# Routing by scans, weights computed beside the sends, and normalised rows written straight into the rows to send

**Profile.** The page is one execution under the profiler, slowest core; times in us unless marked ns, Lnnn a source line. Parts: engine busy times, 40 slices in busy tenths (PEclk is TensorE's granted clock), DMA queues, the critical chain, the costliest instruction groups (busy, mean ns, idle before and its releaser), DMA issues. The chain is left out here.

```text
span 1710.9 us, 41528 instructions
## 1 busy us (share of the span) xinstructions
PE 1256.8 (73%) x14170; PEld 1021.0 (60%) x14170; DVE 1040.0 (61%) x2557; ACT 818.9 (48%) x2300; POOL 550.3 (32%) x710
## 2 busy tenths in 40 slices
PE   4998996674999077650571999995079289999878
PEld 3886775454999066540461788874079256666646
DVE  5786774442555656642246688865035579999733
ACT  2554443323666056420340555542046169999843
POOL 3221210573445035405451333320634132222100
PEclk8999995787999578855785899995579679999979
DMA  6109500111221320001224100000121310000001
GB/s 202 33 21 165 92 2 1 35 49 56 64 64 53 101 96 16 1 1 37 73 65 141 52 14 13 12 2 1 45 60 58 111 30 12 10 12 10 2 13 37
DMA packets 100758, 79.48 MB, mean 46 GB/s; under 512 B 11504, under 2 KB 94448, under 8 KB 99696
## 3 DMA queue, kind: packets, MB, share of 16 engines
q1 hardware_dynamic: 91632, 58.86, 13.6%
q0 software_dynamic: 8960, 18.43, 3.2%
HBM read 46.71 MB, written 30.55 MB: 45 GB/s over the span
## 5 line engine op out<-in xcount | busy, mean ns | idle before, releaser
L269 ACT ACTIVATE big<-bankS 128x1024 f32<-128x1024 f32 x128 | 131.0, 1023 | 187.4 <-PE bankS L336 187.4
L1342 POOL DMA_INDIRECT outputs<-big,places x152 | 147.7, 971 | 182.6 <-DVE big L1375 179.3
L1392 ACT ACTIVATE key_on<-bankS,b 128x128 f32<-128x128 f32 x528 | 152.9, 368 | 105.2 <-PE bankS L1410 104.1
L1355 DVE COPY big<-w_big 128x512 f32 (+1 forms) x152 | 60.2, 396 | 214.0 <-PEq L1271 93.5
L185 DVE TENSOR_REDUCE xnT<-bankS 128x8 f32<-128x1024 f32 x128 | 156.4, 1222 | 33.1 <-PE bankS L329 33.0
L1410 PE MATMUL bankS<-key_on,big 128*128 128x128 f32 x1056 | 154.8, 289 | 15.1 <-issue 6.7
L329 PE MATMUL bankS<-kz,two 32*128 32x256 f32 x1024 | 153.6, 419 | 9.4 <-ACT two L298 5.1
L1404 PE MATMUL bankT<-ident,big 128*128 128x128 f32 x152 | 43.6, 291 | 153.2 <-DMA big<-rows_in 152.5
L550 ACT ACTIVATE big<-big,top 128x128 f32<-128x128 f32 x512 | 152.8, 389 | 2.6 <-DVE top L473 2.6
L1410 PEld LDWEIGHTS bankS<-key_on,big 128*128 128x128 f32 x1056 | 136.3, 200 | 27.2 <-issue 18.6
L336 PE MATMUL bankS<-two 32*128 32x256 f32 x1024 | 147.8, 406 | 2.8 <-issue 1.7
(11 more groups left out here) (294 smaller groups left out, 3182.3 us busy)
## 6 DMA issues: line engine op xcount, KB each, us to landing
big<-rows_in SPq DMA_DIRECT2D x38, 258.0 KB, 2.7
big<-outputs SPq DMA_DIRECT2D x16, 512.0 KB, 4.0
rows_in<-key_neg SPq DMA_DIRECT2D x5, 1548.0 KB, 15.7
ctxT<-in_ctxT SPq DMA_DIRECT2D x96, 64.0 KB, 1.8
w_big<-in_w SPq DMA_DIRECT2D x2, 2304.0 KB, 11.2
w_big<-in_w SPq DMA_DIRECT2D x2, 2048.0 KB, 10.4
outputs<-big,places POOLq DMA_INDIRECT x152
rows_in<-key_neg SPq DMA_DIRECT2D x2, 1032.0 KB, 19.9
```

The source lines that it names most:

```text
L269: nc.scalar.activation(B.probsT[n % 2][:, pair * 1024:(pair + 1) * 1024], ST[:], ACT.Exp).then_inc(expd, 1)
L1342: nc.gpsimd.indirect_dma_start(core.outputs, bass.IndirectOffsetOnAxis(ap=core.places[:, t:t + 1], axis=0), X.y[:, t % 8 * D:(t % 8 + 1) * ...
L1392: last = nc.scalar.activation(X.hT[t.in8 % 4][:, k * P:(k + 1) * P], S[t.slot][:, k * P:(k + 1) * P], w.act, bias=w.b1[:, bass.ds(e * C + ...
```

**Starting point.**

| what | us |
|---|---|
| median of 3 runs (lowest 1711.69, highest 1715.15) | 1712.12 |
| the profiled execution: its own time / its span | 1712.66 / 1710.9 |
| TensorE busy (73% of the span) | 1256.8 |
| VectorE busy (61%) | 1040.0 |
| ScalarE busy (48%) | 818.9 |
| GpSimd busy (32%) | 550.3 |
| layer 0: first VectorE operation of `route` / first send | 290.07 / 313.07 |
| layer 1: the same | 761.37 / 781.29 |
| layer 2: the same | 1182.30 / 1202.98 |
| one `route` operation on 256 elements, mean | 0.42 |
| the same with elements in a permuted order (line 1205), mean | 0.62 |
| end of layer 0's dense stage: last VectorE operation / last send | about 377.7 / 396.6 |

**Computes.**

```python
x = x + tanh(g_xattn[l]) * attention_l(layernorm(x), ctx, ctx, ...)
x = x + tanh(g_ffn[l]) * feed_forward_l(layernorm(x), ...)

# layer 0: two experts and a shared one
scores = sigmoid(xf @ Wg.T + bg + bias)
top_scores, top_idx = top_k(scores, 2)
combined = einsum('td,te->td' over chosen experts, expert_out, weights)
return shared + combined

# layers 1 and 2: one expert
probs = softmax(tokens @ router)
expert, max_prob = argmax(probs), max(probs)
# layer 2 only
pos = cumsum(onehot, axis=0)[token, expert] - 1
kept = pos < C                      # C = 768
y = expert_out[expert] * (max_prob * kept)
```

**Modification.**

- `norm_and_route`: for the routed layers VectorE writes the normalised rows into `xn_all`, the array that is sent (129 columns per row, the last one being the row's number), and TensorE reads them there. ScalarE's copy into `xn_all` is gone, in layer 0 also its second copy of the turned rows. The quads are unrolled instead of partly in a loop.
- `route`: the arrays inside are kept by expert and then tile. The choice is made on the logits (layers 1, 2) with a fused operation. The running counts over tiles are one `tensor_tensor_scan` instead of five doubling steps, the tiles per expert come from a rounding, and their ends from a second scan. TensorE's matmul of counts comes first and has a semaphore of its own.
- `weigh_and_count` is new: the weights, the capacity test and the expert of each tile, run by VectorE in the block of the sends (in layer 0 ahead of VectorE's loop of the dense stage).
- The first numbering of rows runs on GpSimd inside `route`.
- The arrays of `route` lie in `key_on` instead of `big`.

```diff
+    def normed(q, j):
+        if routed:
+            return tile_of(core.xn_all, q.n * B4 + j, RW)[:, 0:D]
+        return core.quad_xn[q.slot][:, j * D:(j + 1) * D]
+    def turned(q):
+        return tile_of(core.xnT, q.n, W) if dense else core.quad_xnT[q.slot][:]
...
-        for c in range(4):
+        for c in range(NBLK):
             step(Batch(0, c))
-        with eng.Fori(0, (NBLK - 4) // 2) as i:
-            step(Batch(i, 4))
-            step(Batch(i, 5))
...
-                wait(dve, xnT_ready, q.n - 1)
-                if routed:
-                    wait(dve, xn_kept, q.n - 1)
+                if not routed:
+                    wait(dve, xnT_ready, q.n - 1)
                 for j in range(B4):
                     n = q.n * B4 + j
-                    last = nc.vector.tensor_scalar(core.quad_xn[q.slot][:, j * D:(j + 1) * D], tile_of(core.x, n), tile_of(core.mean, n, 1),
+                    last = nc.vector.tensor_scalar(normed(q, j), tile_of(core.x, n), tile_of(core.mean, n, 1),
...
-                if routed:
+                if not dense:
                     wait(act, logit_ready, q.n - 1)
-                    nc.scalar.activation(core.quad_xnT[q.slot][:], T[q.slot][:], ACT.Copy).then_inc(xnT_out, 1)
-                if dense:
-                    nc.scalar.activation(tile_of(core.xnT, q.n, W), T[q.slot][:], ACT.Copy).then_inc(xnT_out, 1)
-                if routed:
-                    nc.scalar.activation(tile_of(core.xn_all, q.n, B4 * RW).rearrange("p (j c) -> p j c", c=RW)[:, :, 0:D],
-                                         core.quad_xn[q.slot][:].rearrange("p (j d) -> p j d", d=D), ACT.Copy).then_inc(xn_kept, 1)
...
+            def first_of_largest(out, values, exponent):
+                link(nc.vector.tensor_reduce(out=R.top[:], in_=by_tile(values), op=ALU.max, axis=AX))
+                last = nc.vector.tensor_tensor(by_tile(R.gap), by_tile(values), row(R.top), ALU.subtract)
+                if exponent:
+                    last.then_inc(act_in, 1)
+                    dve.wait_ge(act_in, 1)
+                else:
+                    link(last)
+                link(nc.vector.scalar_tensor_tensor(out=R.mark[:], in0=R.gap[:], scalar=0.0, in1=core.countdown[:], op0=ALU.is_equal, op1=ALU.mult))
+                link(nc.vector.tensor_reduce(out=R.best[:], in_=by_tile(R.mark), op=ALU.max, axis=AX))
+                link(nc.vector.tensor_tensor(tile_first(out), by_tile(R.mark), row(R.best), ALU.is_equal))
             if two:
                 dve.wait_ge(act_out, 1)
-                first_of_largest(R.one, R.prob, R.top, R.mark, R.best)
-                link(nc.vector.tensor_scalar(R.left[:], R.one[:], -1.0, 1.0, ALU.mult, ALU.add))
-                link(nc.vector.tensor_tensor(R.left[:], R.prob[:], R.left[:], ALU.mult))
-                link(nc.vector.tensor_tensor(R.left[:], R.left[:], R.one[:], ALU.subtract))
-                first_of_largest(R.other, R.left, R.top, R.mark, R.best)
-                link(nc.vector.tensor_tensor(R.chosen[:], R.one[:], R.other[:], ALU.add))
+                first_of_largest(R.one, R.prob, False)
+                link(nc.vector.scalar_tensor_tensor(out=by_tile(R.left), in0=tile_first(R.one), scalar=-2.0, in1=by_tile(R.prob), op0=ALU.mult, op1=ALU.add))
+                first_of_largest(R.other, R.left, False)
+                nc.vector.tensor_tensor(R.chosen[:], R.one[:], R.other[:], ALU.add).then_inc(rank_in, 1)
             else:
-                link(nc.vector.tensor_reduce(out=R.top[:], in_=v3(core.logits), op=ALU.max, axis=AX))
-                nc.vector.tensor_tensor(v3(R.left), v3(core.logits), row(R.top), ALU.subtract).then_inc(act_in, 1)
-                dve.wait_ge(act_out, 1)
-                link(nc.vector.tensor_reduce(out=R.best[:], in_=v3(R.prob), op=ALU.add, axis=AX))
-                link(nc.vector.reciprocal(R.top[:], R.best[:]))
-                link(nc.vector.tensor_tensor(v3(R.prob), v3(R.prob), row(R.top), ALU.mult))
-                first_of_largest(R.one, R.prob, R.top, R.mark, R.best)
-                link(nc.vector.tensor_copy(R.chosen[:], R.one[:]))
-            nc.vector.engine_nop().then_inc(rank_in, 1)
+                first_of_largest(R.one, core.logits, True)
+                nc.vector.engine_nop().then_inc(rank_in, 1)
+            dve.wait_ge(count_ready, 1)
...
+            link(nc.vector.tensor_tensor_scan(R.mark[:], core.running[:], core.bankT[1][:, 0:N], 0.0, ALU.mult, ALU.add))
+            link(nc.vector.tensor_scalar(R.tiles[:], by_expert(R.mark)[:, :, NB - 1], 0.5 * P - 0.5, 1.0 / P, ALU.add, ALU.mult))
+            link(nc.vector.tensor_scalar(R.tiles[:], R.tiles[:], WHOLE, None, ALU.add))
+            link(nc.vector.tensor_scalar(R.tiles[:], R.tiles[:], -WHOLE, None, ALU.add))
+            link(nc.vector.tensor_tensor_scan(R.ends[:], core.ones[:, 0:E], R.tiles[:], 0.0, ALU.mult, ALU.add))
+            nc.vector.tensor_tensor(R.starts[:], R.ends[:], R.tiles[:], ALU.subtract).then_inc(chain, 1)
+            done[0] += 1
             dve.wait_ge(rank_ready, 1)
...
-            link(nc.vector.memset(R.two[:], 0.0))
-            link(nc.vector.tensor_copy(R.two[:, E:N], core.bankT[1][:, 0:N - E]))
-            a, b = R.two, R.mark
-            for shift in (1, 2, 4, 8, 16):
-                k = shift * E
-                nc.vector.tensor_copy(b[:, 0:k], a[:, 0:k]).then_inc(chain, 1)
-                done[0] += 1
-                link(nc.vector.tensor_tensor(b[:, k:N], a[:, k:N], a[:, 0:N - k], ALU.add))
-                a, b = b, a
-            link(nc.vector.tensor_tensor(R.count[:], a[:, N - E:N], core.bankT[1][:, N - E:N], ALU.add))
-            link(nc.vector.tensor_tensor(v3(b).rearrange("p n e -> p e n"), R.count[:].rearrange("p (e o) -> p e o", o=1).to_broadcast([P, E, NB]),
-                                         core.tile_start[:].rearrange("p (n e) -> p e n", e=E), ALU.is_gt))
-            link(nc.vector.tensor_reduce(out=R.tiles[:], in_=v3(b).rearrange("p n e -> p e n"), op=ALU.add, axis=AX))
-            c, d = R.tiles, R.scan[0]
-            for k, other in ((1, R.scan[0]), (2, R.scan[1]), (4, R.scan[0])):
-                nc.vector.tensor_copy(other[:, 0:k], c[:, 0:k]).then_inc(chain, 1)
-                done[0] += 1
-                link(nc.vector.tensor_tensor(other[:, k:E], c[:, k:E], c[:, 0:E - k], ALU.add))
-                c = other
-            ends = c
-            link(nc.vector.tensor_tensor(R.starts[:], ends[:], R.tiles[:], ALU.subtract))
-            link(nc.vector.tensor_tensor(a[:], a[:], core.bankT[0][:, 0:N], ALU.add))
-            if capacity is not None:
-                link(nc.vector.tensor_scalar(R.left[:], a[:], float(capacity), None, ALU.is_le))
-                link(nc.vector.tensor_tensor(R.prob[:], R.prob[:], R.left[:], ALU.mult))
...
+            link(nc.vector.tensor_tensor(R.rank[:], R.mark[:], core.bankT[0][:, 0:N], ALU.add))
+            link(nc.vector.scalar_tensor_tensor(out=by_expert(R.gap if two else R.left), in0=R.starts[:].rearrange("p (e o) -> p e o", o=1).to_broadcast([P, E, NB]), scalar=float(P),
+                                                in1=by_expert(R.rank), op0=ALU.mult, op1=ALU.add))
+            place = R.gap if two else R.left
             for c, one in enumerate((R.one, R.other) if two else (R.one,)):
-                link(nc.vector.tensor_tensor(b[:], one[:], a[:], ALU.mult))
-                link(nc.vector.tensor_reduce(out=R.best[:], in_=v3(b), op=ALU.add, axis=AX))
+                link(nc.vector.tensor_tensor(R.mark[:], one[:], place[:], ALU.mult))
...
+                link(nc.vector.tensor_reduce(out=R.best[:], in_=tile_first(R.mark), op=ALU.add, axis=AX))
                 link(nc.vector.tensor_scalar(core.slots[c][:], R.best[:], -1.0, None, ALU.add))
-                link(nc.vector.tensor_tensor(b[:], one[:], R.prob[:], ALU.mult))
-                link(nc.vector.tensor_reduce(out=R.best[:], in_=v3(b), op=ALU.add, axis=AX))
-                link(nc.vector.tensor_scalar(core.weights[c][:], R.best[:], tg, None, ALU.mult))
-            i3 = core.tile_number[:].rearrange("p (i e) -> p i e", e=E)
-            link(nc.vector.tensor_tensor(core.tile_mark[:].rearrange("p (i e) -> p i e", e=E), i3,
-                                         ends[:].rearrange("p (o e) -> p o e", o=1).to_broadcast([P, TILES2, E]), ALU.is_ge))
-            link(nc.vector.tensor_reduce(out=core.tile_sum[:], in_=core.tile_mark[:].rearrange("p (i e) -> p i e", e=E), op=ALU.add, axis=AX))
-            link(nc.vector.tensor_scalar(core.tile_expert[:], core.tile_sum[:], float(E - 1), None, ALU.min))
...
+        @block.gpsimd
+        def _(pool):
+            number_rows(nc, core, 0).then_inc(core.numbered, 1)
+            core.numbered_before += 1
+            pool.wait_ge(core.numbered, core.numbered_before)
...
-            nc.tensor.matmul(core.bankT[0][:, 0:N], core.upper[:], R.chosen[:], start=True, stop=True)
```

(143 more changed lines are left out.)

6 lines of the change are left out of this document (removed).

**After the run.** Change in run time: -2.3%.

The kernel after took 1672.49 us (median of 4 runs, 1667.26 to 1675.22) beside 1711.9 us for the kernel before (4 runs, 1707.48 to 1715.15). The ratio is 0.9772, with a 95% interval of 0.9753 to 0.979: 39 us less, between 36 and 42. The two intervals don't meet, so each is narrower than the kernels really repeat from one set to the next; the two middles, 39.0 and 30.2 us, average to 34.6 us.

The account below looks back on a forecast made before the run. The prediction took each route's dependent VectorE chain, with nothing working beside it, as time of the kernel. Routes 32.5 plus norms 3.5 make 36 us off 1712.1, so 1676 us; it forecast 1677 us, between 1670 and 1686.

Parts of the forecast that it names:

- Layer 1's route: VectorE chain from layer 1's norm to the first send, 19.9 us: forecast 11 us less in all.
- Choosing the expert: Layer 1's route up to the wait for TensorE: eleven steps of about 0.46 us become five, about 3 us less.
- the wait for TensorE: Layer 1's route, gap of 2.31 us ahead of the memset: two matmuls become one, 1 us less.
- the counting: Layer 1's route, memset to slots, 7.8 us: one scan for a doubling sum, and short steps, 4.2 us: 3.6 less.
- The part behind the slots: Layer 1's route: weights and tile counts (3.0 us) go beside the sends, numbering (0.7) beside the chain: 3.5 us less.
- the numbering of the rows: Layer 1's route: 0.7 us that goes beside the chain, counted within the 3.5 us.
- Layer 2: Layer 2's route, the same chain as layer 1's with two capacity operations more: 12 us less.
- Layer 0: Layer 0's route: the second choice keeps its steps, but two sets of weights leave the chain: 9.5 us less.
- Layer 0's gain counts in full: Layer 0's dense stage: sends end it at 396.6, VectorE at about 377.7, so 4 us of weights fit the slack.
- The norms: Three norms: third block's 1.41 us wait for ScalarE's copy goes, TensorE bounds the rest: about 1.2 us each, 3.5 less.
- The rival, that the throttle answers shorter pauses with a lower mean clock: TensorE's 1256.8 us of work: 5% less clock adds 63 us, about 1739 us; slower given 0.02.

Follow-up runs that it names:

- the kernel after again: The kernel after, unedited, run in a second set beside the kernel before: 1676.77 us, ratio 0.9823 (0.9801 to 0.9845).

**Why the prediction was right, and where it was not.**

The prediction gave 1677 us, between 1670 and 1686, out of 32.5 us less from the routes and 3.5 from the norms. Two sets of runs gave 1672.49 and 1676.77 us for the kernel after, 39.0 and 30.2 us less than the kernel before of each. That one of them meets the forecast to the microsecond is luck: the two sets differ by more than that, and so do the kernels before in them.

The main cause is that the three routes, the stretches from a norm's last logits to the first send, became shorter while no other work of the kernel could go on beside them: 23.00, 19.92 and 20.68 us became 13.67, 8.77 and 8.77, 32.4 us less. With dead operations added that bring them back to 63.35 us in all, and everything else left new, the kernel took 1.0001 times the time before (0.9977 to 1.0024). With the new routing and the old norm it took 0.9806 times the time before (0.977 to 0.9842), 33.3 us less.

- *Layer 1's route, forecast at 11 us less:* 11.15. Choosing the expert gave 3.2 us of 3, the wait for TensorE 0.9 of 1, and the counting 4.0 of 3.6; in it the scan over 256 elements was taken as 0.8 us and took 0.69. The part behind the slots gave 3.1 us and not 3.5. There the numbering of the rows, 0.7 us on GpSimd, was to leave the chain and shorten it; it left, and gave 0.05 us, as the first send still comes 0.67 us into its block. The misses made up for each other.
- *Layer 2, forecast 12:* 11.9. *Layer 0, forecast 9.5:* 9.3.
- *Layer 0's gain counts in full, because the sends end the dense stage beside them:* so it was. From the first send to the end of the last it took 83.53 us before and 83.33 after, and VectorE, with 4.5 us of weights ahead of its loop, still ended 19.0 us before the last send did. With those weights put back ahead of the sends in all three layers, the routes took 11.6 us more, the stretches behind them were not shorter (596.4 us in all beside 596.3 and 597.5), and the ratio to the kernel before rose from 0.9772 or 0.9823 to 0.9873.
- *The norms, forecast at 1.2 us each for the wait of 1.41 us that VectorE had for ScalarE's copy:* this is the step that failed. The three norms gave 0.6, 0.0 and 0.2 us from TensorE's first transposes to the last logits. The wait was there, but by its rows TensorE, which bounds the norm at 2.45 us a quad, was at that time in the logits of the first quad and not waiting for VectorE. With copies and waits put back and the quads left unrolled, TensorE came to the third quad 3.55 us after its first beside 3.53, the three norms took 0.6 us more, and the kernel 1677.37 us beside 1676.77. (Three times 1.2 is also 3.6 and not 3.5.)
- *Not seen:* the unrolled quads shortened layer 3's norm, which has no logits and in which TensorE had stood idle for 0.5 us before each pair of quads in the loop, and 0.18 us unrolled. From TensorE's first transposes to the first dense matmul it took 11.14 us before, and 10.11 or, where the clock rose earlier, 9.67 after. The norms together gave 1.8 to 2.3 us and not 3.5, and the larger half in the layer for which nothing was forecast.
- *The rival, that the throttle answers shorter pauses with a lower mean clock:* no sign of it. The median over the runs of the mean granted clock was 0.853 with the change and 0.849 before in the same set, and the 32 us that went had stood at 0.50, which alone lifts the mean by some 0.007 (an estimate from these numbers). Nor do the runs show that shorter pauses raise the clock elsewhere: the kernel with the routes padded back to their length had 0.849, beside 0.846 before in its set.

Routes and norms make 34.2 to 34.7 us. One set measured 39.0 us and the other 30.2, on either side of it. In the first pair of traces some 5 us more lay in unchanged work. Of these, 2.8 us lay between the first sends and the next norms, and they are scatter: that part took 599.1 us in the trace before, 596.3 and 597.5 in two traces of the kernel after, and 594.4 in the padded kernel, with routes as long as before. The other 2.5 us are how late TensorE's clock rose in the last dense stage, where the same kernel took 5.01 and 6.52 us for the same ten matmuls.

One rival stays open: that the unrolled quads let the clock rise earlier. The last layer's part took 76.7 to 78.7 us in the six traces with unrolled quads, and 79.1 and 80.7 in the two with the loop, about 2.2 us apart in the mean, where the norm's own rows hold 1.0 to 1.5. The new norm alone in the kernel before measured 6.2 us (2.4 to 9.8), more than the 2.3 us of its rows, with a median clock of 0.852 beside 0.846. No run separates these, and the norm alone was run in one set only.

**What to carry to other kernels.**

Where a block has one engine in a dependent chain and every other engine at rest, sum the chain's rows with the gaps and the block change, and expect the saving one for one. Ask of each result when it is first read: what is read only later (here the weights) goes beside the next long job, even if that engine has more to do there, as long as another engine ends the stage. A wait on an engine's row is worth its length only if the engine that bounds the stage was waiting as well, which the bounding engine's own rows tell. And a small operation ahead of a send, here the numbering, is worth its length only if the send could start without it.

**What the runs showed of the hardware.**

A scan over 256 float32 elements, read from PSUM and on-chip memory, took 0.687 us, where a plain operation of that size took 0.42, and over 8 elements it took 0.17 us, as the plain ones here did. It still replaces twelve operations. The Trainium skill, page "DVE: opcode table, instruction layouts, handler registers and perf-mode slots", section "6. Datapath and trigger behaviour", says that the built-in scan runs at half throughput. By that, the trace agrees: 0.52 us for the step from 8 to 256 elements, beside 0.25 for the plain operation.

Operations that write or read the 256 elements in permuted order, 128 bytes apart, took 0.59 us (write) and 0.58 us (reduction) beside 0.42. Keeping the arrays by expert, which the scan needs, thus costs 0.3 us in each route with one choice.

The first attention, which no kernel here touches, took 245.9 us in the profiled execution of the kernel before, 243.6 to 250.9 us in those of six others, and 236.7 us in that of the kernel after again; with such a spread in unchanged work, a difference of 5 us between two single executions of this kernel says nothing.
